# Moving GpSimd's preparatory work from the gradient stage into the expert stage

## What was changed

On GpSimd, one weight split stays where the weights arrive; two splits wait for the first product of the expert stage, the set-up follows, then the fp4 rounding (with the fourth split in its middle) after the new weight W0n, and the phase wrapping comes last, after the normalisation xn.0 in iteration 22. TensorE waits for each split only ahead of the iteration that needs it (0, 4, 8, 12). VectorE's mask of the exponents moves from gradient step 5 to expert iteration 9. The turning of the fp4 weights moves from iterations 15, 17, 19 to 16, 18, 19. The scratch of the wrapping (kk, TURNS) moves to the raw w12 weights. Lists of step names, which only number the counters, are left out.

```diff
-        COS, TURNS = w("w3", 0, SEQ), SR[:, 13 * T:15 * T]
+        COS, TURNS = w("w3", 0, SEQ), w("w12", 2 * T, 4 * T)
-        kk, qw, qtmp = SR[:, 9 * T:11 * T], SR[:, 9 * T:9 * T + 768 + QH], SR[:, 12 * T:12 * T + 768 + QH]
+        kk, qw, qtmp = w("w12", 0, 2 * T), SR[:, 9 * T:9 * T + 768 + QH], SR[:, 12 * T:12 * T + 768 + QH]
@@ gradients_vector
-                (chain(normalised(7), quant_exponents(dve)), 0, 4),
+                (normalised(7), 0, 4),
@@ experts_tensor
-                if k in (15, 17, 19):
-                    turn_fp4((k - 15) // 2)
+                if k in (16, 18, 19):
+                    turn_fp4((16, 18, 19).index(k))
-            pe.wait_ge(pool_done, done(wl, "w12l.3"))
             for k in sets:
+                if k in (0, 4, 8, 12):
+                    pe.wait_ge(pool_done, done(wl, f"w12l.{k // 4}"))
@@ experts_scalar
-                elif k in (16, 18):
-                    name, to = ("qg", QgT) if k == 16 else ("qu", QuT)
+                elif k in (17, 18):
+                    name, to = ("qg", QgT) if k == 17 else ("qu", QuT)
@@ experts_vector
                 new_weights(k)
+                if k == 9:
+                    dve.wait_ge(pool_done, done(wl, "qv"))
+                    dve.tensor_scalar(qtmp.bitcast(i32), qw.bitcast(i32), 0x7F800000, None, ALU.bitwise_and).then_inc(dve_done, step(md, "qe"))
@@ prepare_gpsimd
-            pool.wait_ge(rest_in, 64)
-            (phase wrapping: k0 k1 turns0 r0 turns1 r1 turns2 r2 clip)
-            for k in range(4):
+            def low_half(k):
                 c = slice(2 * T * k, 2 * T * k + 2 * T)
                 pool.wait_ge(act_done, done(ga, f"w12h.{2 * k + 1}"))
                 pool.tensor_tensor(w12l[:, c], w("w12", 2 * T * k, 2 * T * k + 2 * T), w12h[:, c].bitcast(f32), ALU.subtract)\
                     .then_inc(pool_done, step(wl, f"w12l.{k}"))
-            (fp4 rounding: qv, wait for qe, qmagic qsum qround qout)
+            low_half(0)
+            pool.wait_ge(rest_in, 64)
+            pool.wait_ge(pe_done, done(mp, "h.0"))
+            low_half(1)
+            low_half(2)
             (set-up, unchanged)
+            pool.wait_ge(dve_done, done(md, "w0n"))
+            then_wait(pool.tensor_tensor(b16(qw), b16(w_fp4), QR[:, 0:70].unsqueeze(2).to_broadcast([128, 70, QB]), ALU.mult), "qv")
+            pool.wait_ge(dve_done, done(md, "qe"))
+            pool.tensor_scalar(qtmp, qtmp, 1.0, 1.5 * 2.0 ** 22, ALU.max, ALU.mult).then_inc(pool_done, step(wl, "qmagic"))
+            low_half(3)
+            pool.wait_ge(pool_done, done(wl, "qmagic"))
+            then_wait(pool.tensor_tensor(qw, qw, qtmp, ALU.add), "qsum")
+            then_wait(pool.tensor_tensor(qw, qw, qtmp, ALU.subtract), "qround")
+            then_wait(pool.tensor_tensor(b16(qw), b16(qw), QS[:, 0:70].unsqueeze(2).to_broadcast([128, 70, QB]), ALU.mult), "qout")
+            pool.wait_ge(dve_done, done(md, "xn.0"))
+            (phase wrapping, unchanged: k0 k1 turns0 r0 turns1 r1 turns2 r2 clip)
```

More of the change, by code:

```diff
@@ L1028, in prepare_gpsimd @@
             pool.tensor_scalar(col(8), col(8), -1.0, None, ALU.mult).then_inc(pool_done, step(wl, "setup"))
+            pool.wait_ge(dve_done, done(md, "w0n"))
[8 more added lines that the diff above has]
+            pool.wait_ge(dve_done, done(md, "xn.0"))
+            then_wait(pool.tensor_scalar(kk, SIN[:], 1.0 / (2.0 * np.pi), 1.5 * 2.0 ** 23, ALU.mult, ALU.add), "k0")
+            then_wait(pool.tensor_scalar(kk, kk, 1.5 * 2.0 ** 23, None, ALU.subtract), "k1")
+            for k, part in enumerate(TWO_PI_PARTS):
+                then_wait(pool.tensor_scalar(TURNS, kk, -part, None, ALU.mult), f"turns{k}")
+                then_wait(pool.tensor_tensor(SIN[:], TURNS, SIN[:], ALU.add), f"r{k}")
+            then_wait(pool.tensor_scalar(SIN[:], SIN[:], PI_BELOW, -PI_BELOW, ALU.min, ALU.max), "clip")
         def quant_scales(dve, chained):
@@ L1045, in quant_scales @@
             dve.tensor_scalar(QR[:, 0:70], QR[:, 0:70], 1.0 - 2.0 ** -24, None, ALU.mult).then_inc(dve_done, step(gd, "qn"))
-        def quant_exponents(dve):
-            dve.wait_ge(pool_done, done(wl, "qv"))
-            yield dve.tensor_scalar(qtmp.bitcast(i32), qw.bitcast(i32), 0x7F800000, None, ALU.bitwise_and).then_inc(dve_done, step(gd, "qe"))
         fsil = S[13:15]
```

## The program it belongs to

```python
# layer 0, gradients of a two-layer memory over all tokens, and new weights
pre1 = k @ W0d.T
a1 = jax.nn.silu(pre1)
err = jnp.clip(a1 @ W1d.T - v, -ERR_CLIP, ERR_CLIP)
d2 = scale * err
g1 = jnp.clip(jnp.einsum('bsd,bse->de', d2, a1), -GRAD_CLIP, GRAD_CLIP)
d1 = d2 @ W1d * _silu_deriv(pre1)
g0 = jnp.clip(jnp.einsum('bsd,bse->de', d1, k), -GRAD_CLIP, GRAD_CLIP)
# layer 0, experts: 8 experts, top 2; w12 (8, 512, 128), w3 (8, 128, 256)
# layer 3: pos_phases (2048, 128) enter sin and cos; needed only there
# layer 3, fp4 weights (I, H = 352, 128), in blocks of 16
scale = jnp.maximum(jnp.max(jnp.abs(xb), axis=-1, keepdims=True) / 6.0, 1e-12)
idx = jnp.searchsorted(_MID, jnp.abs(xb / scale))
q = _GRID[idx] * jnp.sign(xb) * scale
```

## The kernel as it stood

| what | value |
|---|---|
| time, median of 3 | 312.79 us (309.48 to 315.06) |
| the profiled execution's own time | 311.58 us |
| its span on the slowest core | 309.8 us (cores 304.5 to 309.8) |
| PE / DVE / ACT / POOL busy | 249.6 / 219.4 / 116.4 / 81.5 us |
| gradient stage, first product to the last | about 20 to 99 us |
| expert stage | about 99 to 185 us |
| 20 to 60 us: PE, DVE, POOL busy | 27.6, 36.8, 32.9 of 40 us |
| granted clock in 50 to 60 and 80 to 90 us | 0.50 and 0.74 |
| 100 to 160 us: PE, DVE, POOL busy | 59.8, 36.2, 0 of 60 us; clock 1.00 |
| L603 (normalisation, 128 columns) in the gradient stage | 24 of 686 ns; the shortest 330, the median 340 |
| L650 at 57.97 us | 2.47 us |
| d1p products (L507) start at | 61.70, 68.88, 75.79, 86.68, 95.50 us |
| GpSimd: phase wrapping | 23.7 to 45.5 us |
| GpSimd: fp4 from its second instruction on | 78.2 to 90.0 us |
| L865 (combine) in the expert stage | 64 of 343 ns |

### Its profile

How to read it: one execution, slowest core, us unless ns; L and a number is a source line. 1 busy time by engine, 2 the same in 40 slices (tenths; PEclk the granted TensorE clock), 3 DMA queues, 4 the chain that set the end, 5 groups by cost and what they waited for, 6 DMA issues and landing times.

```text
span 309.8 us, 3654 instructions; the slowest of 8 cores (304.5 to 309.8 us)
## 1 busy us (share of the span) xinstructions
PE 249.6 (81%) x1266; PEld 191.2 (62%) x1266; DVE 219.4 (71%) x586; ACT 116.4 (38%) x207; POOL 81.5 (26%) x84
## 2 busy tenths in 40 slices
PE   1998681899689999999997995993689969958345
PEld 1866550677567888888886883782436844435244
DVE  2799699987852476456664468367979596398894
ACT  1252650244322223423241353645276143862111
POOL 0009999400894000000000000002330001377650
PEclk9999685599959999999999998798759977955957
DMA  7997000000000400000000000000000000000000
GB/s 182 258 350 300 0 0 0 0 2 1 1 2 0 152 2 0 2 0 0 3 0 0 2 0 0 0 4 0 0 1 0 2 1 0 0 0 2 0 0 34
DMA packets 1890, 10.09 MB, mean 33 GB/s; under 512 B 336, under 2 KB 720, under 8 KB 1360
## 3 DMA queue, kind: packets, MB, share of 16 engines
q1 hardware_dynamic: 1872, 9.86, 10.1%
HBM read 9.59 MB, written 0.26 MB: 32 GB/s over the span
## 4 chain that ended last, share of the span: by engine, by line
PE 52%; DVE 27%; DMA 8%; ACT 7%; issue 4%; SPq 2%; DVEq 0%
PE bank L723 9%; DMA W<-pack_dram 8%; PE bank L712 4%; PE bank L710 4%; PE bank L711 4%; PE bank L444 2%; DVE TOK L603 2%; DVE SR L650 2%; PE bank L507 2%; PE bank L1531 2%; DVE SR L648 2%; PE bank L513 2%; PE bank L1074 2%; PE bank L298 2%; PE bank L1117 1%
## 5 line engine op out<-in xcount | busy, mean ns | idle before, releaser
L938 DVE TENSOR_TENSOR SR<-SR,bank 128x512 f32<-128x512 f32 x32 | 22.0, 687 | 34.9 <-ACT SR L852 32.1
L852 ACT ACTIVATE SR<-bank 128x512 f32<-128x512 f32 x32 | 19.1, 597 | 57.5 <-PE bank L712 52.4
L723 PEld LDWEIGHTS bank<-W,SR 128*128 128x128 f32 x256 | 32.7, 191 | 3.1 <-issue 1.2
L723 PE MATMUL bank<-W,SR 128*128 128x128 f32 x256 | 33.5, 275 | 0.0
L1490 POOL MEMSET W<- 1x512 f32 x2 | 1.0, 517 | 118.0 <-DVE TOK L1218 118.0
L710 PE MATMUL bank<-xl,w12h 128*128 128x512 f32 x64 | 27.8, 435 | 0.0
L712 PE MATMUL bank<-xh,w12h 128*128 128x512 f32 x64 | 25.4, 396 | 0.0
L711 PE MATMUL bank<-xh,w12l 128*128 128x512 f32 x64 | 25.0, 390 | 0.0
L444 PEld LDWEIGHTS bank<-W,SR 128*128 128x128 f32 x96 | 13.3, 156 | 18.0 <-issue 9.4
L444 PE MATMUL bank<-W,SR 128*128 128x128 f32 x96 | 16.3, 298 | 7.7 <-DVE SR L663 7.7
L865 DVE SCALAR_TENSOR_TENSOR TOK<-bank,ROUTE,TOK 128x128 f32<-128x128 f32 x64 | 18.0, 344 | 3.5 <-PE bank L723 3.4
(11 more groups left out here) (403 smaller groups left out, 622.4 us busy)
## 6 DMA issues: line engine op xcount, KB each, us to landing
W<-pack_dram SPq DMA_DIRECT2D x1, 3072.0 KB, 24.3
W<-pack_dram SPq DMA_DIRECT2D x1, 1546.5 KB, 17.7
TOK<-ints_dram SPq DMA_DIRECT2D x1, 1152.0 KB, 6.3
TOK<-tok_dram SPq DMA_DIRECT2D x2, 512.0 KB, 7.9
TOK<-tok_dram SPq DMA_DIRECT2D x1, 1024.0 KB, 12.3
W<-pack_dram SPq DMA_DIRECT2D x1, 581.5 KB, 7.3
SIN<-phase_dram SPq DMA_DIRECT2D x1, 512.0 KB, 12.4
ROWS<-rows_dram SPq DMA_DIRECT2D x1, 323.0 KB, 12.9
```

Of the source, the lines that this page charges most:

```text
L723: p = pe.matmul(blk(bank[6 + m % 2], i), blk(gt[k % 3], i), w("w3", 256 * (m % E) + 128 * c, 256 * (m % E) + 128 * c + 128), start=(c == 0 ...
L852: act.activation(sil[c], bank[2 + 2 * c][:], ACT.Silu).then_inc(act_done, step(ma, f"sil.{k}"))
L938: dve.tensor_tensor(gt[k % 3], sil[c], bank[3 + 2 * c][:], ALU.mult).then_inc(dve_done, step(md, f"gated.{k}"))
```

## On the chip

Run time went down by 5.8%.

The kernel after takes 293.64 us (median of 4 runs, 291.87 to 295.15) against 312.65 us for the kernel before on the same chip (309.48 to 315.06). The ratio is 0.942, with a 95% interval of 0.931 to 0.953: 19 us less. The profiled execution took 295.08 us, with a span of 293.3 us on the slowest core (286.0 to 293.3).

What follows compares the result with a forecast made beforehand. VectorE, held up by GpSimd, was taken to pace the gradient stage, with TensorE busy without a gap in the expert stage. 312.8 - 20.7 (13, 1.8 and 5.9) + 1.5 = 293.6 us, range 288 to 301; faster 0.94.

Steps and rivals of the forecast that it cites:

- step 2 of the gradient stage: In the gradient stage: square-root steps shorter by 2.1 twice and 0.7 twice, four normalisations by 7.4, 13 us in all.
- step 3's held operation: In the third step of the gradient stage: 1.8 us gained once GpSimd's work leaves the stage.
- steps 6 and 7, from one d1p product to the second after it: Late gradient stage, 75.8 to 95.5 us: two steps took 19.7 us; at the undisturbed 6.9 us each, 5.9 us less.
- gradient stage from step 2 on: The gradient stage's gains of 13, 1.8 and 5.9 us, together 20.7 us off the kernel.
- The two large groups of the expert stage: VectorE's gating product and combine in the expert stage: they read PSUM, so GpSimd was claimed not to hold them up.
- The forecast's way to a slower kernel: Expert stage: 64 combines held up and doubled, 0.34 to 0.69 us each, 22 us, kernel 316 us; slower given 0.02.
- the 1.5 us for the expert stage: Loss allowed in the expert stage for the exponent mask (0.7 us of VectorE) and small SBUF operations held up.
- the fp4 deadline: Expert stage: rounding from its second instruction, with a split, takes 14 us from iteration 9; first transposition at iteration 16, over 15 us later.
- All operands in SBUF: Gradient stage: VectorE operations with only SBUF operands stretch until a GpSimd instruction ends (0.69 to 2.92 us); PSUM operands escape.

## Review

### Why the forecast of 293.6 us came out, and the step that missed

**Main cause.** In the gradient stage VectorE operations with two inputs in SBUF, and its normalisations, stood still until GpSimd's running instruction (a weight split, an addition or the clip of the wrapping, an fp4 instruction) had ended, and VectorE was on the path. With GpSimd's work out of the stage, the stretch from step 2 to the first expert product fell from 66.0 to 45.7 us, and the kernel from 312.65 to 293.64 us. Three findings show that it is a hold that goes by GpSimd's instruction, and not a sharing:

- With GpSimd's instructions cut into pieces of 128 and 160 columns, left where they were, the longest hold of a 16-column step fell from 2.2 us to 0.2, the longest normalisation from 2.45 to 0.51 us and step 2 from 22.1 to 9.7 us, though GpSimd was busy without a gap (part of step 2's fall comes from splits that slid out of it).
- With the phase wrapping alone put back, three VectorE operations of 16 columns took 2.35, 0.99 and 2.32 us and ended within 0.04 us of the end of GpSimd's instructions.
- With the fp4 rounding alone put back, two 512-column operations took 3.55 and 2.92 us again, not 0.69.

The Trainium skill, page "SBUF — State Buffer", section "Who interferes with whom", says that the two engines share a pair of ports, that VectorE contends for it when it has two inputs in SBUF or runs in a two-port mode, and that "Whoever issues first gets the shared pair for the whole instruction; the other fully blocks (not throttle)". By that rule the traces agree for these instructions: the three ends just named fall together, and shorter GpSimd instructions gave shorter holds. For the multiplications of the wrapping they differ, as the last section shows.

**Term by term.**

| step of the forecast | forecast | measured |
|---|---|---|
| step 2 of the gradient stage | -13 us | -12.3 us (22.1 to 9.8) |
| step 3's held operation | -1.8 us | -1.8 us (2.47 to 0.69) |
| steps 6 and 7, from one d1p product to the second after it | -5.9 us | -6.3 us (19.7 to 13.4) |
| gradient stage from step 2 on | -20.7 us | -20.2 us |
| expert stage | +1.5 us | +3.7 us (81.5 to 85.2); 83.6 us on four cores |
| rest of the kernel | 0 | -0.1 us |

That the median lies 0.04 us from the forecast is luck. The four runs spread from 291.87 to 295.15 us, and the two profiled executions differ by 16.5 us (spans of 309.8 and 293.3 us), where the terms of the forecast gave 19.2. What the evidence bears out is the mechanism and the term of 20.7 us for the gradient stage, within 0.5 us on the slowest core.

**Where the parts of the gain lie.** The best order measured has the fourth split ahead of the fp4 rounding (ratio 0.927). Against it the fp4 rounding put back into the gradient stage (ratio 0.955) costs 0.029 of 312.19 us, 8.9 us, and wrapping and four splits put back together (ratio 0.977) cost 0.051, 15.9 us. The sum, 24.8 us, stands beside the 23 us between 0.927 and 1. So they add up within 2 us, and no large hidden slack took any.

**The two large groups of the expert stage were not held, as forecast.** In the kernel after the combine runs four operations in 1.12 us at 102.58 us and in 1.13 us at 107.38 us, beside GpSimd's instructions of 4.04 us at 102.83 and 2.35 us at 106.83 us, as it does with GpSimd idle (1.12 us); the gating products take 0.69 us. Each has one tensor input in SBUF and one in PSUM. The forecast's way to a slower kernel, combines that double (22 us), had no part in it.

**The step that failed: the 1.5 us for the expert stage.** I gave them to the exponent mask and to small operations held up. The mask took 0.73 us, but the loss came from elsewhere. TensorE needs the fourth weight split at iteration 12; I had read only the deadline of the fp4 weights at iteration 16. The split stood behind a GpSimd instruction of 4.04 us that itself waits for VectorE at iteration 9, and ended at 109.18 us, while TensorE was ready at 107.3. Behind the wait of 1.9 us the products ran at a lower clock (0.63 us each, not 0.39; granted clock 0.91 in 100 to 120 us, 1.00 in the kernel before). With the split alone moved ahead of the rounding, the expert stage took 81.5 us, what it took before the change, and the kernel 289.08 us, ratio 0.927 (0.924 to 0.929). The wrapping and the fp4 deadline went as forecast: the rounding ended at 116.5 us, and the wrapping ran from 141.4 to 162.5 us, ahead of the end of the stage at 167.

**TensorE's clock followed.** In 50 to 60 us the granted clock was 0.50 before (19 products, VectorE held) and 1.00 after (63 products). The held steps cost twice: the two d1p products (L507) of step 6 took 2.08 us behind the two long operations, and 1.02 to 1.12 us in the other steps from 60 us on.

### What to carry to other kernels

Where VectorE is on the path, look for one of its lines whose mean is far above its shortest (here 686 and 330 ns), and lay GpSimd's timeline beside it: ends that fall together mean a hold (within 0.04 us for the 16-column steps here, while 512-column operations ended 0.3 to 0.6 us behind GpSimd's). Put GpSimd's long instructions where VectorE mostly reads PSUM, or cut them, but count what a piece costs (0.14 us with VectorE idle, 0.24 beside it). And when GpSimd's work is put in a new order, give every result a deadline on the engine that needs it, not only the last one.

### What the runs showed of the hardware that I had not expected

"All operands in SBUF", the forecast's rule for what is held, was too wide. The batch-norm statistics read and write SBUF alone, and were not held: in the kernel before, nine of them take 1.83 us beside GpSimd's wrapping, as with GpSimd idle (VectorE's timeline, and GpSimd's):

```profile
30.66 1.83 DVE L591 BATCH_NORM_STATS2 STAT<-TOK 128x6 f32<-128x128 f32 x9
...
28.51 2.79 POOL L989 TENSOR_SCALAR SR<-SR 128x1024 f32<-128x1024 f32 x1
31.38 2.35 POOL L990 TENSOR_TENSOR SIN<-SR,SIN 128x1024 f32<-128x1024 f32 x1
```

The reduction over the fp4 blocks wasn't held either: 1.31 us beside GpSimd's pieces, 1.32 us with GpSimd idle. (Those pieces were of the wrapping's multiplications, so this is the weaker evidence.) The same section of the Trainium skill ("SBUF — State Buffer", "Who interferes with whom") says that an instruction with at most one SBUF input does not contend unless it runs in a mode that takes both ports, which copies and tensor_scalar can enter. The traces agree: statistics and reduction ran free, tensor_scalar normalisations and even a 16-column tensor_scalar (2.32 us) were held.

Second, the length of the held operation does not matter. With wrapping and splits put back, four 16-column steps in a row, 0.17 us each when free, took 2.26 to 2.30 us each, one for each split. So a chain of many small steps can pay for every long GpSimd instruction beside it.

Third, not every GpSimd instruction holds to its end. In the kernel before, two 512-column operations with two inputs in SBUF ran free within a multiplication of the wrapping (L989), and a 16-column step held by the next one was let go at 40.22 us, 1.1 us after that began and 1.7 us before it ended (VectorE's timeline, then GpSimd's):

```profile
35.17 0.69 DVE L648 SCALAR_TENSOR_TENSOR SR<-SR 128x512 f32<-128x512 f32 x1 [2.23 <-ACT SR L533]
35.90 0.69 DVE L650 SCALAR_TENSOR_TENSOR SR<-SR 128x512 f32<-128x512 f32 x1
...
39.32 0.90 DVE L307 TENSOR_SCALAR LN<-RT 128x16 int32<-128x16 int32 x1
...
33.82 2.77 POOL L989 TENSOR_SCALAR SR<-SR 128x1024 f32<-128x1024 f32 x1
...
39.12 2.79 POOL L989 TENSOR_SCALAR SR<-SR 128x1024 f32<-128x1024 f32 x1
```

The multiplication reads SBUF, so by the rule quoted from the Trainium skill, a hold for the whole instruction, both 512-column operations should have waited. The measurement goes the other way, and its cause stays open. The holds to the end of an instruction stood beside the wrapping's additions and its clip, the splits and the fp4 instructions.
